# A graph network kernel: ysum read in halves with the cosines split around the last sums, sta_lo on VectorE, adj_t of two graphs loaded behind adj

## The edit

Three edits. ScalarE reads the first half of ysum as soon as its last product is done (new semaphore y_first), and in the last slot of a phase TensorE runs three of the six cosine products before the last low sums and three behind them. sta_lo is computed on VectorE in place of GpSimd. The loads of adj_t for graphs 0 and 1 get later places in the list of loads.

```diff
--- before.py
+++ after.py
@@ -245,6 +245,7 @@
         lo_pool = sem("lo_pool")
         hi_summed = sem("hi_summed")
         item_done = sem("item_done")
+        y_first = sem("y_first")
         y_read = by_half("y_read")
         stage_full = by_half("stage_full")
         stage_read = by_half("stage_read")
@@ -313,7 +314,8 @@
                         NT * plan.pos[plan.sums[(k - ADJ_PAIRS) // (NT // 2)]] + 2 * ((k - ADJ_PAIRS) % (NT // 2)) + 2
                     loads.append((max(free, NT * plan.pos[0, g] + 2 * j - 16), 1, "adj", g, j))
                     free = -99 if g < 2 else NT * plan.pos[3, g - 2] + 2 * j
-                    loads.append((max(free, NT * plan.pos[1, g] + 2 * j - 24), 2, "adjt", g, j))
+                    ready = (1, 1, 7, 11)[j] if g == 0 else NT * plan.pos[1, g] + 2 * j - (10 if g == 1 else 24)
+                    loads.append((max(free, ready), 2, "adjt", g, j))
                 loads.append((plan.at["O_add", g] + 1, 3, "out", g, 0))
             loads.append((plan.at["E_bn", 0] - 15, 3, "cst", 0, 0))
             for _, _, what, g, j in sorted(loads):
@@ -344,12 +346,13 @@
 
         @block.tensor
         def _(pe):
-            def cosines(s):
+            def cosines(s, portion=slice(0, 6)):
+
                 q, (f, g) = s % NT, phase(s)
                 c = cos_item(s)
                 i = plan.cos_index[f, g] % 2
                 hi, lo = ht_hi[i], ht_lo[i]
-                if c >= 2:
+                if c >= 2 and portion.start == 0:
                     pe.wait_ge(ew_done, c - 1)
                 cols = slice(q * P, (q + 1) * P)
                 products = [(lo, hi), (hi, lo), (hi, hi)]
@@ -357,13 +360,14 @@
                     order = [(p, h) for h in range(2) for p in products]
                 else:
                     order = [(p, h) for p in products for h in range(2)]
-                for (sta, mov), h in order:
+                for (sta, mov), h in order[portion]:
                     if q == 0 and (sta, mov) == products[0]:
                         pe.wait_ge(stage_read[h], stage_nth["tr", (f, g)] + 1)
                     part = slice(h * HALF, (h + 1) * HALF)
                     mm = nc.tensor.matmul(gram[:, c % 2, part], sta[:, cols], mov[:, part],
                                           start=(sta is lo), stop=(sta is hi and mov is hi))
-                mm.then_inc(cos_done, 1)
+                if portion.stop == 6:
+                    mm.then_inc(cos_done, 1)
 
             def sum_high(s):
                 q, p = s % NT, s // NT
@@ -392,6 +396,8 @@
                     part = slice(h * HALF, (h + 1) * HALF)
                     mm = nc.tensor.matmul(ysum[:, part], sta_hi[p % 2][:, q * P:(q + 1) * P],
                                           mov_lo[:, s % RING_LO, part], start=False, stop=(q == NT - 1))
+                    if h == 0 and q == NT - 1:
+                        mm.then_inc(y_first, 1)
                 mm.then_inc(item_done, 1)
 
             def product(name, key, operand, ready):
@@ -415,9 +421,16 @@
                     sum_high(s)
                     if s % NT > 0:
                         sum_low(s - 1)
-                    if s % NT == NT - 1:
-                        sum_low(s)
-                if 0 <= s + COS_AHEAD < SLOTS and is_cos(s + COS_AHEAD):
+                ahead = 0 <= s + COS_AHEAD < SLOTS and is_cos(s + COS_AHEAD)
+                if 0 <= s < SLOTS and s % NT == NT - 1:
+
+
+                    if ahead:
+                        cosines(s + COS_AHEAD, slice(0, 3))
+                    sum_low(s)
+                    if ahead:
+                        cosines(s + COS_AHEAD, slice(3, 6))
+                elif ahead:
                     cosines(s + COS_AHEAD)
                 for g in plan.due("O_out", s):
                     product("O_out", g, lambda t, cols: yt[:, cols], (y_read, plan.pos[3, g] + 1))
@@ -581,6 +594,14 @@
                     i, n = norm_of(f, g)
                     inverse_root(2 + i, n, rnorm[plan.cos_index[f, g] % 4])
 
+                for f, g in plan.due("sta_lo", s):
+                    p = plan.pos[f, g]
+                    src = val[norm_of(f, g)[0]] if f else h_sb
+                    for h, ts, cols in HALVES:
+                        dve.wait_ge(sta_hi_done[h], plan.nth("sta_hi", (f, g)) + 1)
+                        nc.vector.tensor_tensor(tiles(sta_lo[p % 2][:, cols]), src[:, ts, :],
+                                                tiles(sta_hi[p % 2][:, cols]).bitcast(F32), ALU.subtract)\
+                            .then_inc(sta_lo_done[h], 1)
                 for g in plan.due("E_bn", s):
                     n = plan.nth("E_bn", g)
                     statistics(0, n, x_sb[g % 2], [x_in[g % 2]] * 2, 16 * (g // 2 + 1))
@@ -663,8 +684,11 @@
                     p = plan.pos[f, g]
                     if p > 0:
                         act.wait_ge(stage_full[1], yt_user(p) + 1)
-                    act.wait_ge(item_done, NT * (p + 1))
                     for h, _, cols in HALVES:
+                        if h == 0:
+                            act.wait_ge(y_first, p + 1)
+                        else:
+                            act.wait_ge(item_done, NT * (p + 1))
                         nc.scalar.activation(yt[:, cols], ysum[:, cols], ACT.Relu if f in (1, 2) else ACT.Copy)\
                             .then_inc(y_read[h], 1)
                 for g in plan.due("B_root", s):
@@ -740,14 +764,6 @@
             for s in range(plan.first, plan.end):
                 if 0 <= s + LO_AHEAD < SLOTS and not lo_on_dve(s + LO_AHEAD):
                     low_part(s + LO_AHEAD)
-                for f, g in plan.due("sta_lo", s):
-                    p = plan.pos[f, g]
-                    src = val[norm_of(f, g)[0]] if f else h_sb
-                    for h, ts, cols in HALVES:
-                        pool.wait_ge(sta_hi_done[h], plan.nth("sta_hi", (f, g)) + 1)
-                        nc.gpsimd.tensor_tensor(tiles(sta_lo[p % 2][:, cols]), src[:, ts, :],
-                                                tiles(sta_hi[p % 2][:, cols]).bitcast(F32), ALU.subtract)\
-                            .then_inc(sta_lo_done[h], 1)
 def kernel(x, adj, L0_gnn_W, L0_gnn_b, L1_gnn_W0, L1_gnn_b0, L1_gnn_W1, L1_gnn_b1, L1_gnn_W2, L1_gnn_b2):
     import numpy as np
     import concourse.bacc as bacc
```

## What the kernel has to compute

```python
def _L0_gnn_ref(embeddings, adjacency_matrix, cost_matrix, W, b):
    degree = adjacency_matrix.sum(axis=-1)[:, :, None]
    sum_neighbors = jnp.einsum('bid,bij->bjd', embeddings, cost_matrix) / degree
    concatenated = jnp.concatenate([embeddings, sum_neighbors], axis=-1)
    return jax.nn.relu(jnp.einsum('bnk,dk->bnd', concatenated, W) + b)

def _adapt_conv(h, edge_weight, W, b, is_last):
    h = h @ W + b
    norm = jnp.linalg.norm(h, axis=-1, keepdims=True)
    nh = h / jnp.maximum(norm, EPS)
    cos = jnp.einsum('bij,bkj->bik', nh, nh)
    ew = edge_weight * cos
    h = jnp.einsum('bpq,bqc->bpc', ew, h)
    if not is_last:
        h = jax.nn.relu(h)
    return h

h = jnp.maximum(_layernorm(x, axis=-1), 0.0)
x = x + _L0_gnn_ref(h, adj, adj, L0_gnn_W, L0_gnn_b)
h = jnp.maximum(_layernorm(x, axis=-1), 0.0)
x = x + _L1_gnn_ref(h, adj, ...)        # three times _adapt_conv
```

## Baseline

| | before |
|---|---|
| median of 3 runs | 856.03 us (854.97 to 862.48) |
| profiled execution, its time / span | 851.99 us / 850.2 us |
| TensorE matmul busy | 763.0 us, 90% |
| VectorE busy | 550.2 us, 65% |
| ScalarE busy | 489.8 us, 58% |
| GpSimd busy | 575.1 us, 68% |
| granted TensorE clock, mean | 0.978 |
| TensorE busy, 0 to 15, 15 to 32, 32 to 41, 41 to 62 us | 3.97, 11.09, 7.59, 12.12 us |
| GB/s in the first three of 40 slices (21.3 us each) | 353, 410, 232 |

### Its profile

How to read it: one execution, slowest core, us unless ns; L and a number is a source line. 1 busy time by engine, 2 the same in 40 slices (tenths; PEclk the granted TensorE clock), 3 DMA queues, 4 the chain that set the end, 5 groups by cost and what they waited for, 6 DMA issues and landing times.

```text
span 850.2 us, 11329 instructions
## 1 busy us (share of the span) xinstructions
PE 763.0 (90%) x3712; PEld 624.9 (74%) x3712; DVE 550.2 (65%) x1092; ACT 489.8 (58%) x1081; POOL 575.1 (68%) x452
## 2 busy tenths in 40 slices
PE   4657889998899999998899999998899999999996
PEld 4546767786777777877677787776777787787775
DVE  5465556667777656565878765576777765665563
ACT  6445546575684565566667554457568456555462
POOL 1104479882747788895474879887174778889895
PEclk9889999999999999999999999999999999999999
DMA  9960200004443260001543450000454220000001
GB/s 353 410 232 1 74 1 2 1 1 149 166 156 100 99 222 2 1 1 53 205 142 121 150 195 28 1 1 1 148 186 138 100 100 25 1 1 2 1 0 50
DMA packets 34251, 76.89 MB, mean 90 GB/s; under 512 B 1296, under 2 KB 17680, under 8 KB 34192
## 3 DMA queue, kind: packets, MB, share of 16 engines
q1 hardware_dynamic: 34192, 76.16, 25.5%
HBM read 71.96 MB, written 4.19 MB: 90 GB/s over the span
## 4 chain that ended last, share of the span: by engine, by line
PE 44%; ACT 15%; POOL 15%; DVE 14%; issue 9%; DMA 2%; POOLq 0%; ACTq 0%; DVEq 0%
PE gram L364 16%; PE ysum L384 13%; POOL mov_lo L736 13%; PE stage L407 8%; PE ysum L393 6%; ACT squares L698 5%; DVE ew L457 5%; ACT mov_hi L618 3%; ACT val L635 3%; POOL sta_lo L748 3%; PE stage L409 2%; ACT ht_hi L686 2%; DVE pair L488 2%; DVE mov_lo L466 1%; DMA adj_sb<-in_adj 1%
## 5 line engine op out<-in xcount | busy, mean ns | idle before, releaser
L736 POOL TENSOR_TENSOR mov_lo<-ew,mov_hi 128x512 fp32r<-128x512 f32 x384 | 490.3, 1306 | 225.4 <-ACT mov_hi L618 212.1
L618 ACT ACTIVATE mov_hi<-ew 128x1024 fp32r<-128x1024 f32 x192 | 202.8, 1058 | 272.9 <-DVE ew L457 242.4
L457 DVE SCALAR_TENSOR_TENSOR ew<-gram,rnorm,adjt_sb 128x1024 f32<-128x1024 f32 x192 | 244.3, 1279 | 154.9 <-PE gram L364 138.6
L384 PE MATMUL ysum<-mov_hi,sta_hi 128*128 128x512 f32 x512 | 173.6, 410 | 25.6 <-ACT yt L668 13.0
L393 PE MATMUL ysum<-mov_lo,sta_hi 128*128 128x512 f32 x512 | 163.3, 399 | 24.3 <-POOL mov_lo L736 18.5
L384 PE MATMUL ysum<-mov_hi,sta_lo 128*128 128x512 f32 x512 | 164.8, 393 | 0.0
L393 PEld LDWEIGHTS ysum<-mov_lo,sta_hi 128*128 128x128 f32 x512 | 96.0, 188 | 58.1 <-POOL mov_lo L736 32.0
L384 PEld LDWEIGHTS ysum<-mov_hi,sta_hi 128*128 128x128 f32 x512 | 90.8, 190 | 47.8 <-issue 24.4
L364 PE MATMUL gram<-ht_hi,ht_lo 128*128 128x512 f32 x384 | 123.8, 394 | 1.5 <-DVE ew L457 1.5
L364 PE MATMUL gram<-ht_lo,ht_hi 128*128 128x512 f32 x384 | 123.8, 394 | 0.0
L364 PE MATMUL gram<-ht_hi 128*128 128x512 f32 x384 | 123.6, 393 | 0.0
(11 more groups left out here) (43 smaller groups left out, 617.7 us busy)
## 6 DMA issues: line engine op xcount, KB each, us to landing
adj_sb<-in_adj SPq DMA_DIRECT2D x32, 1024.0 KB, 6.0
adjt_sb<-in_adj_t SPq DMA_DIRECT2D x32, 1024.0 KB, 5.1
x_sb<-in_x SPq DMA_DIRECT2D x8, 512.0 KB, 5.3
out<-x_sb SPq DMA_DIRECT2D x8, 512.0 KB, 3.2
cst<-in_consts SPq DMA_DIRECT2D x1, 640.0 KB, 4.9
```

What stands on the lines that cost most here:

```text
L384: mm = nc.tensor.matmul(ysum[:, part], sta[:, q * P:(q + 1) * P], mov_hi[:, s % RING_HI, part], start=(q == 0 and sta is hi), stop=False)
L457: nc.vector.scalar_tensor_tensor(out=ew[:, c % RING_EW, :], in0=gram[:, c % 2, :], scalar=rnorm[plan.cos_index[f, g] % 4][:, q:q + 1], in1 ...
L618: nc.scalar.activation(mov_hi[:, s % RING_HI, :], src, ACT.Copy).then_inc(hi_done, 1)
L736: nc.gpsimd.tensor_tensor(mov_lo[:, s % RING_LO, cols], ew[:, c % RING_EW, cols], mov_hi[:, s % RING_HI, cols].bitcast(F32), ALU.subtract)\
```

## A guess before measuring

TensorE was taken to bound the steady stretches, idling in the load-bound start and at the ends of the 32 phases. Gains of 11 + 14 + 3 = 28 us off 856 gave 828 us, range 817 to 843.

## Timing with the edit

New time over old: 0.9899, so faster.

The changed kernel takes 844.91 us, the median of 20 runs (843.71 to 852.47), against 855.12 us for the kernel before (20 runs, 848.34 to 862.48). The ratio is 0.9899 with a 95% interval of 0.9875 to 0.9922: 1.0% faster, where 3.3% was forecast. A ratio here is that of the means of the runs in the chip's fast state (one of the 20 runs of the kernel before was in the slow one), so it differs a little from the quotient of the medians. The profiled execution took 845.75 us, with a span of 844.0 us.

A forecast was written before the change was run, and what follows sets the result against it.

The forecast's parts named there:

- 11 us at the start: Load-bound start: adj pairs of the first two graphs land by about 35 us, not near 47; 11 us of 12.
- 14 us less waiting for mov_lo and sta_lo at phase ends: Phase ends: moving sta_lo to VectorE and three cosine products before the last low sum save 14 of 21.5 us.
- 3 us less waiting for yt: Reading ysum by halves takes some 0.5 us off at each of ten places, 3 us of 13.0 us.
- The step that failed: Each phase: sta_lo's two halves add 2.7 us on GpSimd but cost 1.3 us on VectorE, which is 65% busy.
- The split and the halves: Phase ends: three cosine products before the last low sum cover about 0.7 us; ysum read by halves gives 3 us.
- The strongest counter case: VectorE waits for sta_hi, delaying ew about 1 us each phase while GpSimd slows; with 5 us at the start, 860 us.

The follow-up runs named there:

- 11 quiet sites: Changed kernel with sta_lo on VectorE only at 11 of 32 sites, where VectorE has no statistics, x_sb or sum tiles, plus graph 0's first sum: 832.13 us.
- 21 other sites: Changed kernel with sta_lo on VectorE in the other 21 of 32 sites and on GpSimd in the 11: 847.68 us, ratio 0.9978.

## Afterwards

### Why the prediction was wrong

The prediction was 828 us, from 817 to 843, as the sum of three gains: 11 us at the start, 14 us less waiting for mov_lo and sta_lo at phase ends, and 3 us less waiting for yt. Measured were 844.91 us. In the trace the waits for mov_lo and sta_lo together fell from 21.5 to 14.5 us, 7 us in place of 14, and those for yt rose by 8.8 us.

**The main cause.** sta_lo on VectorE did not gain, it cost. Moved there alone, it made the kernel 7.6 us slower (861.38 against 853.8 us, ratio 1.0080, 1.0051 to 1.0109). With sta_lo put back on GpSimd and the rest of the change kept, the kernel took 835.2 us, 9.7 us less than with all three edits (ratios to the kernel before 0.9760, 0.9694 to 0.9826, and 0.9899, 0.9875 to 0.9922).

**The step that failed.** The prediction said that GpSimd runs behind because of sta_lo's 2.7 us in each phase, and that on VectorE it costs 1.3 us on an engine that is only 65% busy. For most halves the durations were about right: the median of one is 684 ns on VectorE and 1294 ns on GpSimd; but 12 of the 64 on VectorE took 1.0 to 1.8 us. What was wrong above all was to take VectorE's average as room in every phase. The phases are of different kinds. In phases with layer norm statistics, TensorE waits for a chain through VectorE, and VectorE does its work in a fixed order in which sta_lo now stands ahead of ew.

Phase (3, 3), the third convolution of graph 3, shows it. Before, the timeline of VectorE has ew directly after TensorE's cosines, and nbias 12.6 us later:

```profile
466.43 1.28 DVE L457 SCALAR_TENSOR_TENSOR ew<-gram,rnorm,adjt_sb 128x1024 f32<-128x1024 f32 x1 [2.56 <-PE gram L364]
...
479.01 0.77 DVE L499 SCALAR_TENSOR_TENSOR nbias<-mean,rstd 128x8 f32<-128x8 f32 x1
```

ScalarE and then TensorE follow from nbias, in the same trace:

```profile
479.88 3.19 ACT L635 ACTIVATE val<-x_sb,nbias,rstd 128x128 f32<-128x128 f32 x8 [1.08 <-DVE nbias L499]
...
483.21 0.63 PE L409 MATMUL stage<-cst,val 128*128 128x128 f32 x4 [0.91 <-ACT val L635]
```

In the changed kernel VectorE takes sta_lo first, and everything down the chain is 1.2 us later:

```profile
465.39 2.36 DVE L602 TENSOR_TENSOR sta_lo<-val,sta_hi 128x512 fp32r<-128x512 f32 x2 [1.81 <-ACT sta_hi L738]
467.68 1.27 DVE L470 SCALAR_TENSOR_TENSOR ew<-gram,rnorm,adjt_sb 128x1024 f32<-128x1024 f32 x1
...
480.25 0.77 DVE L512 SCALAR_TENSOR_TENSOR nbias<-mean,rstd 128x8 f32<-128x8 f32 x1
```

```profile
481.11 3.19 ACT L656 ACTIVATE val<-x_sb,nbias,rstd 128x128 f32<-128x128 f32 x8 [1.54 <-DVE nbias L512]
...
482.90 0.63 PE L415 MATMUL stage<-cst,val 128*128 128x128 f32 x4 [1.19 <-ACT val L656]
484.44 0.63 PE L415 MATMUL stage<-cst,val 128*128 128x128 f32 x4 [0.91 <-ACT val L656]
```

ew moves from 466.43 to 467.68, nbias from 479.01 to 480.25, TensorE's second group of products of val from 483.21 to 484.44. The phase itself began 0.3 us earlier than before (463.55 against 463.84 us) and still ends 1.2 us later, so it is 1.5 us longer.

Phase (2, 4), the second convolution of graph 4, shows the other chain, the one behind the wait for yt. ScalarE reads ysum only after the mov_hi that stands ahead of it, and that waits for an ew behind the statistics. In the changed kernel, VectorE first and then ScalarE:

```profile
560.72 1.28 DVE L602 TENSOR_TENSOR sta_lo<-val,sta_hi 128x512 fp32r<-128x512 f32 x2
...
565.55 2.47 DVE L470 SCALAR_TENSOR_TENSOR ew<-gram,rnorm,adjt_sb 128x1024 f32<-128x1024 f32 x2
```

```profile
566.86 1.06 ACT L639 ACTIVATE mov_hi<-ew 128x1024 fp32r<-128x1024 f32 x1 [2.57 <-DVE ew L470]
567.83 1.06 ACT L692 ACTIVATE yt<-ysum 128x512 f32<-128x512 f32 x2
```

```profile
564.66 0.62 PE L397 MATMUL ysum<-mov_lo,sta_hi 128*128 128x512 f32 x2
...
568.55 0.76 PE L388 MATMUL ysum<-mov_hi,sta_hi 128*128 128x512 f32 x1 [2.59 <-ACT yt L692]
```

The last low product is over at 565.28 us, but ysum is not read before 567.83 us. Releasing its first half earlier gives nothing where ScalarE is the late one. Before, the last low product had waited 0.73 us for mov_lo, six cosine products followed it, and the same ew and yt set the end of the phase:

```profile
566.27 0.50 PE L393 MATMUL ysum<-mov_lo,sta_hi 128*128 128x512 f32 x1 [0.73 <-POOL mov_lo L736]
```

```profile
565.13 1.28 DVE L457 SCALAR_TENSOR_TENSOR ew<-gram,rnorm,adjt_sb 128x1024 f32<-128x1024 f32 x1
...
567.40 1.06 ACT L668 ACTIVATE yt<-ysum 128x512 f32<-128x512 f32 x2
```

ew and yt are both 0.4 us later now, though the phase began 0.86 us earlier (541.23 against 542.09 us): together the 1.3 us that the two halves of sta_lo take on VectorE.

Over the run, set against the kernel with sta_lo back on GpSimd, nine phases with statistics (second convolution of graphs 0, 2 and 4, third convolution of graphs 0 to 5) took 12.5 us more with sta_lo on VectorE, and nine quiet ones (first convolution of graphs 2 to 7, second of 6 and 7, third of 6) took 3.3 us less. (One of the nine with statistics, third convolution of graph 4, had a stretch at the lower clock in the kernel with sta_lo back and not in the changed one, so the 12.5 us are rather too few.) When sta_lo went to VectorE only at its 11 quiet sites the kernel took 832.13 us; with the 21 other sites it took 847.68 us on the same chip.

By the Trainium skill ("Trainium Architecture — The Big Picture", Inside one NeuronCore), each engine has its own instruction stream and synchronizes only through semaphores. The trace agrees: ew stands behind sta_lo in VectorE's stream and began at 467.68 us, though TensorE's cosines for it were over at 466.11 us. The skill ("GPSIMD Engine Reference", 8. Key points) also has VectorE about twice as fast as GpSimd at elementwise work, and the medians of a half, 684 against 1294 ns, agree; a move by that rule alone still lost time here.

**The start: mechanism right, size near, one term left out.** 11 us were forecast for adj ahead of adj_t. With the loads alone the kernel took 844.9 us, 8.9 us less (ratio 0.9868, 0.9801 to 0.9935). The prediction divided the bytes by the data rate and so let all adj pairs of the first two graphs land by 35 us. The seventh of the eight pairs was taken up at 38.29 us (47.44 us before), after a wait of 3.33 us, and the eighth at 40.86 us. Their loads were issued only between 29.76 and 33.59 us:

```profile
29.76 3.83 SPq L333 DMA_DIRECT2D adj_sb<-in_adj  x2
```

The ring has three pairs, and in the program the load of a pair waits until VectorE has formed mov_lo of the pair three before it. This wait the sum did not have. Of the 8.3 us by which the first phase ended earlier, 6 to 7 us lasted into the convolutions.

**The split and the halves: right.** The split sets three of the six cosine products of the next item ahead of a phase's last low sums, and the prediction put about 0.7 us on them. Alone, they and the half reads took the kernel from 853.8 to 842.86 us, 10.9 us less (ratio 0.9842, 0.9781 to 0.9903), and a quiet phase (one without layer norm statistics on VectorE) from 25.89 to 25.24 us, but a phase with statistics not at all (26.04 and 26.05 us). The 14 us of the prediction held both this and the move of sta_lo, and in a quiet phase the two cover the same wait: sta_lo moved saves 0.91 us, the split 0.65 us, both together 0.98 us.

**The waits for yt went the other way.** 3 us less were forecast, and they rose from 13.0 to 21.8 us. With sta_lo back on GpSimd they were 15.0 us, so 6.8 of the 8.8 us belong to sta_lo and 2.0 us to the split, under which yt is waited for in 13 places in place of 10.

**The strongest counter case had the right mechanism.** It named VectorE holding up the next ew by about 1 us a phase while GpSimd slows; the trace shows an ew 1.2 us later in phase (3, 3) and slower GpSimd instructions beside it. It applied this to all phases instead of the ones whose time this chain sets, its 860 us were not worked out from these parts, and nothing of it was taken into the sum.

### What to carry to other kernels

Before work moves to an engine with idle time, look at the phases or stages one by one: which chain does each wait for, does it pass through that engine, and what stands behind the new instruction in its order? Here the same move, made alone, was worth 0.9 us in one kind of phase and cost 1.2 to 1.7 us in another (phases compared at the same granted clock), with the engine 65% busy on average. When two edits relieve the same wait, count it once, and time each of them alone.

### What the runs showed of the hardware

A VectorE tensor_tensor that reads two SBUF tensors got slower beside GpSimd's. In the trace of the changed kernel most sta_lo halves take 0.68 us. In phase (3, 3) the first half, at 465.39 us, took 0.69 us and the second, at 466.00 us, took 1.75 us, while GpSimd's mov_lo halves at 465.49 and 467.17 us took 1.72 and 1.74 us in place of 1.29. So the two halves together held VectorE 2.36 us and not the 1.3 us of the prediction. GpSimd's line over the four mov_lo halves around it:

```profile
463.00 5.91 POOL L760 TENSOR_TENSOR mov_lo<-ew,mov_hi 128x512 fp32r<-128x512 f32 x4 [1.55 <-ACT mov_hi L639]
```

Two halves took 2.54 us in the same place before, so four would take 5.1 us undisturbed:

```profile
463.29 2.54 POOL L736 TENSOR_TENSOR mov_lo<-ew,mov_hi 128x512 fp32r<-128x512 f32 x2 [1.55 <-ACT mov_hi L618]
```

The Trainium skill ("GPSIMD Engine Reference", 8. Key points) says that GpSimd shares its SBUF interfaces with VectorE, with contention for VectorE instructions with two SBUF inputs; these numbers agree with it. Not every half that overlaps is slow, though: six more of the 64 ran beside GpSimd for their whole length and took 0.68 to 0.69 us.

No run took the overlap away by itself, so its share of the 9.7 us stays open, but the trace bounds it. In the three second convolutions among the nine phases with statistics both halves took 0.68 us, and in phase (2, 4) GpSimd ran nothing beside them; these phases still grew by 1.3 us each against the kernel with sta_lo back on GpSimd. There the place in the order costs by itself. In the six third convolutions one half took 1.75 to 1.78 us, and they grew by 1.5 to 1.7 us each (the one at unequal clocks left aside). In phase (3, 3) an undisturbed pair would have let ew begin at about 466.7 in place of 467.68 us (an estimate from 465.39 us and the 1.28 us of a pair), so about 1.0 of its 1.5 us may be due to the overlap.
